# Bias row added earlier on GpSimd; VectorE awaits the root and grows butterfly coefficients in another order

**Profile.** How to read it: one execution, slowest core, us unless ns; L and a number is a source line. 1 busy time by engine, 2 the same in 40 slices (tenths; PEclk the granted TensorE clock), 3 DMA queues, 4 the chain that set the end, 5 groups by cost and what they waited for, 6 DMA issues and landing times.

```text
span 306.5 us, 4827 instructions
## 1 busy us (share of the span) xinstructions
PE 288.3 (94%) x1936; PEld 209.8 (68%) x1936; DVE 241.4 (79%) x352; ACT 198.0 (65%) x305; POOL 42.3 (14%) x32
## 2 busy tenths in 40 slices
PE   7999798998989998999999989899999999998996
PEld 7446465675646875666777889677776676897665
DVE  1647869999998997999799577678887965786792
ACT  5158997757594776867877577476767723495250
POOL 0200000030000004000000999300000002000050
PEclk9999999999999999999999999999999999999999
DMA  7999799797995699999999710668878991600001
GB/s 220 416 432 396 278 369 374 291 390 274 419 351 197 231 391 432 422 382 369 434 386 346 283 80 0 184 225 323 310 274 291 320 328 50 252 1 0 2 0 51
DMA packets 8821, 82.55 MB, mean 269 GB/s; under 512 B 1216, under 2 KB 2048, under 8 KB 3936
## 3 DMA queue, kind: packets, MB, share of 16 engines
q1 hardware_dynamic: 8112, 80.48, 69.0%
q10 hardware_dynamic: 608, 1.37, 1.7%
q0 software_dynamic: 80, 0.41, 0.3%
HBM read 81.86 MB, written 0.39 MB: 268 GB/s over the span
## 4 chain that ended last, share of the span: by engine, by line
PE 58%; DVE 23%; ACT 10%; issue 3%; DMA 3%; POOL 1%; POOLq 0%; ACTq 0%; DVEq 0%
DVE part_lo L1269 12%; PE bank L731 8%; PE bank L733 7%; PE bank L732 7%; PE bank L930 5%; PE bank L735 4%; ACT part_hi L480 4%; DMA ring<-in_stream 3%; PE bank L963 3%; PE bank L742 2%; PE bank L1036 2%; PE bank L1119 2%; PE bank L1133 2%; PE bank L1154 2%; PE bank L748 2%
## 5 line engine op out<-in xcount | busy, mean ns | idle before, releaser
L1269 DVE TENSOR_TENSOR part_lo<-ring,part_hi 128x1024 fp32r<-128x1024 f32 x114 | 135.0, 1220 | 19.7 <-ACT part_hi L480 17.9
L480 ACT CAST part_hi<-ring 128x1024 fp32r<-128x1024 f32 x114 | 116.9, 1049 | 36.3 <-PE bank L733 20.0
L731 PE MATMUL bank<-part_hi,xT_hi 128*96 128x512 f32 x88 | 36.2, 412 | 5.5 <-DVE part_lo L1269 5.5
L733 PE MATMUL bank<-part_hi,xT_lo 128*96 128x512 f32 x88 | 34.7, 394 | 0.0
L732 PE MATMUL bank<-part_lo,xT_hi 128*96 128x512 f32 x88 | 34.5, 392 | 0.0
L731 PEld LDWEIGHTS bank<-part_hi,xT_hi 128*96 128x96 f32 x88 | 14.2, 161 | 15.6 <-DVE part_lo L1269 10.7
L410 POOL TENSOR_TENSOR rstd<-var,minus_half 96x1 f32<-96x1 f32 x3 | 9.9, 3295 | 95.4 <-DVE var L1249 95.4
L731 PE MATMUL bank<-part_hi,z_hi 128*96 128x512 f32 x56 | 22.5, 402 | 0.0
L731 PE MATMUL bank<-part_hi,fm_hi 128*96 128x512 f32 x46 | 19.6, 426 | 3.0 <-DVE part_lo L1269 2.4
L732 PE MATMUL bank<-part_lo,z_hi 128*96 128x512 f32 x56 | 22.1, 394 | 0.0
L733 PE MATMUL bank<-part_hi,z_lo 128*96 128x512 f32 x56 | 22.0, 393 | 0.0
(11 more groups left out here) (226 smaller groups left out, 539.3 us busy)
## 6 DMA issues: line engine op xcount, KB each, us to landing
ring<-in_stream SPq DMA_DIRECT2D x30, 2048.0 KB, 9.2
early<-in_coef SPq DMA_DIRECT2D x4, 992.0 KB, 7.7
ring<-in_stream SPq DMA_DIRECT2D x4, 512.0 KB, 7.1
ring<-in_stream SPq DMA_DIRECT2D x2, 1024.0 KB, 11.3
by_node<-in_ends ACTq DMA_DIRECT2D x1, 1248.0 KB, 9.2
row<-in_rows SPq DMA_DIRECT2D x3, 384.0 KB, 9.1
up_low<-in_coef SPq DMA_DIRECT2D x1, 1024.0 KB, 11.6
up_high<-in_coef SPq DMA_DIRECT2D x1, 1024.0 KB, 11.7
```

The costliest lines, as they stand in the source:

```text
L480: nc.scalar.copy(part_hi[:, n % NSPLIT, :], ring[:, slot_of(i), c * PART:(c + 1) * PART]).then_inc(hi_ready, 1)
L731: nc.tensor.matmul(b, lhs[1][:, tile, :], hi[:, cols], start=start, stop=False)
L733: mm = nc.tensor.matmul(b, lhs[2][:, tile, :], hi[:, cols], start=False, stop=stop)
L1269: nc.vector.tensor_tensor(part_lo[:, n % NSPLIT, :], ring[:, slot_of(i), c * PART:(c + 1) * PART], part_hi[:, n % NSPLIT, :].bitcast(F32), ...
```

**Old kernel.**

| | before |
|---|---|
| time, median of 3 runs | 310.76 us (308.76 to 310.93) |
| profiled execution, its own time | 308.27 us |
| its span | 306.5 us |
| PE busy | 288.3 us (94%) |
| DVE busy | 241.4 us (79%) |
| ACT busy | 198.0 us (65%) |
| POOL busy | 42.3 us (14%) |
| granted TensorE clock | 1.00 |

**Computes.**

```python
# L0 attention: six 1024 x 1024 projections, a mask built from the edge list, softmax, output projection
x = x + attention(layernorm(x)) @ wo.T + bo
# L0 feed-forward: expand to 4096, six low and six high butterfly stages, gelu, butterfly back, contract
h = layernorm(x) @ W_exp + b_exp
for stage in range(12):
    # pairs (a, b) at distance 2**stage
    # na = w00*a + w01*b ; nb = w10*a + w11*b
    ...
```

**Patch.** The DMA of the first bias row is issued behind slab 4 and no longer behind slab 7; GpSimd adds it once the splits of slabs 0 to 4 are done, and no longer once the mask's counts have been read. The coefficients k = 1 are fetched behind slab 13 and no longer behind slab 16. After the variance VectorE waits for GpSimd's root. The three first stages of set k = 0 are grown after three quarters of slab 15, ahead of the expansion's first bias, its fourth stage after that bias; the fifth stage goes in halves after biases 1 and 2 (it was a quarter and three quarters). Set k = 1 begins after bias 3 and no longer after bias 4.

```diff
                 load(i)
-                if i in (7, 19):
-                    bias_row((7, 19).index(i))
+                if i in (4, 19):
+                    bias_row((4, 19).index(i))
                 if i == 11:
                     coef(0)
-                if i == 16:
+                if i == 13:
                     coef(1)
...
             pool.wait_ge(centered1, 2)
-            pool.wait_ge(counts_read, 1)
+            pool.wait_ge(lo_ready, split_no(5, 0))
             add_row(0)
             root(2)
...
             sub_until(15, 0)
             variance(2)
+            dve.wait_ge(rstd_ready, 2)
...
             for n in range(EXP_SLABS):
+                if n == 0:
+                    sub_until(15, 3)
+                    for s in (1, 2, 3):
+                        compose(0, s)
                 sub_until(GNN_SLABS + min(n + 2, EXP_SLABS), 3)
                 dve.wait_ge(exp_turned, n + 1)
                 nc.vector.tensor_tensor(B1[:, 4 * n:4 * n + 4, :],
                                         bank[4 + n % 2][:, 0:4 * T].rearrange("p (k t) -> p k t", t=T),
                                         bexp[:, 4 * n:4 * n + 4, None].broadcast_to([P, 4, T]), ALU.add).then_inc(exp_fm, 1)
-                k = n // 4
-                first = NT // 4 if k == 0 else NT // 2
-                if n % 4 == 0:
+                if n == 0:
+                    compose(0, 4)
+                elif n in (1, 2):
+                    compose(0, 5, slice(0, NT // 2) if n == 1 else slice(NT // 2, NT))
+                elif n == 3:
                     for s in (1, 2, 3):
-                        compose(k, s)
-                elif n % 4 == 1:
-                    compose(k, 4)
-                    compose(k, 5, slice(0, first))
-                elif n == 2:
-                    compose(k, 5, slice(first, NT))
+                        compose(1, s)
+                elif n == 4:
+                    compose(1, 4)
+                elif n == 5:
+                    compose(1, 5, slice(0, NT // 2))
```

**Effect.** The kernel now needs 0.79% less time.

| | before | after |
|---|---|---|
| median of 19 runs each | 310.29 us | 307.23 us |
| ratio after / before, 95% interval | | 0.9921 (0.9893 to 0.9949) |
| profiled execution, its own time | 308.27 us | 306.71 us |
| its span | 306.5 us | 304.9 us |
| PE busy | 288.3 us | 287.9 us |

The interval of the ratio is a gain of 1.6 to 3.3 us. The two traces differ by 1.6 us, which is its low end: the traced execution after, 306.71 us, is the longest of the change's five executions with a granted clock of 1.00 from end to end (305.32 to 306.71 us). In some executions TensorE's granted clock falls behind 265 us (to a mean of 0.85 from 265 to 300 us in four of the eight traces), after everything that the change touches, which adds up to 5 us to a time; so the experiments are read from stages of their traces up to 143 us, where the clock is 1.00 in all of them.

The account below looks back on a forecast made before the run. TensorE, busy 94% of the span, was taken as the bound, shortened only where it idles waiting for VectorE's `part_lo`; 2.0 - 0.7 + 0.4 = 1.7 us off 310.76 gave 309.0 us, range 307.0 to 311.0.

Parts of the forecast that it names:

- run without gaps: From 143 us on TensorE was to run without gaps, so the even pieces and earlier second set bring nothing more.
- The mask, "2.0 us": Attention: moving the bias add from 64.61 us takes 2.07 us off VectorE's mask subtraction; 2.0 us gained.
- VectorE carries the chain to 89 us: Attention: VectorE was taken to carry the chain of waits from the mask subtraction to 89 us.
- TensorE's two waits: Attention, after the mask subtraction: TensorE's waits of 0.98 and 1.27 us can give back the time saved there.
- The collision at 41 us, "0.7 us": Among slab 5's splits: part of the moved 2.42 us add holds up VectorE, whose idle there is small; 0.7 us lost.
- The root, "0.4 us": Expansion: with VectorE waiting the root comes 2.5 us sooner and its later 2.18 us idle goes; net gain 0.4 us.
- the new waiting, 1.3 us: Expansion, after the variance: VectorE's wait for the second root, set against the gain at 1.3 us.
- the growing, 1.5 us: Expansion: three stages of coefficients filling the hole ahead of the next splits, set against the gain at 1.5 us.
- The earlier fetch lies where the DMA engines have room.: Coefficients k = 1 fetched behind slab 13: the DMA engines were said to have room there; no cost was counted.

**Why the forecast held and its two terms did not.**

The prediction was 309.0 us, 1.7 us under before: 1.3 us from the attention (2.0 gained at the mask, 0.7 lost where the add now falls) and 0.4 us from the expansion. Measured were 307.23 against 310.29 us (ratio 0.9921, 0.9893 to 0.9949, or 1.6 to 3.3 us), and 1.6 us between the traces. The direction holds, and the time lies in the stated range of 307.0 to 311.0 us, near its low end. That the 1.6 us of the traces meet the 1.7 us is luck, since two errors cancel: in these traces the attention gave 0.1 us and the expansion 1.49.

**Main cause.** Before, VectorE stood idle for 2.18 us behind the second root, since ScalarE could not go on until GpSimd had the root. The change puts that hole to use: VectorE waits 0.68 us for the root and grows three stages of coefficients for 1.47 us, which then no longer lie between the later slabs. From the variance at the end of the attention to TensorE's fourth transpose of the expansion's result it takes 27.28 us instead of 28.77. All the growing in this stretch takes 5.13 us in either order, so what went is idle time: 2.18 - 0.68 = 1.5 us. With the bias row left as it was, the same stretch took 27.29 us. Behind it both kernels take 162.2 us to the end. TensorE does not run without gaps there, as the prediction had it, but its waits are the same 4.5 us in both.

No single one of the expansion's three edits is needed. Without the wait, the root took 3.96 us again, but the growing still filled the hole, and the stretch was 27.53 us. With the coefficients fetched late, it was 27.26 us. With wait and early fetch but the growing in its old order, it was 27.27 us: the hole was then not filled but closed. Only the wait by itself gave nothing (29.14 us): VectorE came 1.50 us sooner and then waited 1.77 us for slab 17, which lay in the queue behind the coefficients. So the gain is the hole, about 1.5 us, and it can be had by filling or by closing it; closing needs the earlier fetch. The growing with neither wait nor earlier fetch was not tried.

**The mask, "2.0 us".** This step failed. That the add and the mask's subtraction exclude each other is right: the subtraction fell from 2.33 to 0.25 us. The step from there, that VectorE carries the chain to 89 us and TensorE's two waits give all of it back, overlooked the engine just behind VectorE. With the bias row moved alone, VectorE waited 1.20 us for ScalarE, whose copies begin when slab 9 lands, and 0.46 us were left where the mask is added to the scores; the full change had 0.44 us. Of TensorE's two waits the one at 71 us went, the one at 89 us stayed (1.27 us before, 1.32 after). A chain of waits names the last engine and not by how much it is last.

How much is left changes from execution to execution with the landing of slab 9. Four traces have the moved row; slab 9 landed 31.87, 31.84, 30.71 and 30.32 us behind TensorE's wait at 34 us, and 0.44, 0.46, 0.63 and 1.19 us were left at the scores. So the traced pair shows the low end of what the bias row is worth: 0.44 us at the scores, of which 0.17 us went to the earlier fetch behind them and 0.17 us to a later start at 34 us, which leaves the 0.1 us at the variance.

**The collision at 41 us, "0.7 us".** The mechanism was right: the add took 3.12 us there, and the subtraction beside it 2.60 instead of 0.56 us. But VectorE's idle gaps behind it, 0.39, 0.25 and 0.87 us, took most of that up; at the mask VectorE was 0.42 us later than before, and 0.17 us of that was there before the add. The cost is 0.25 us.

**The root, "0.4 us".** The mechanism, that a waiting VectorE shortens the root and its later hole goes, was right; two terms set against it were mis-sized. The first is the new waiting, 1.3 us: the first root's 1.26 us was read as its length alone, but VectorE subtracted beside that one too. Alone it takes 0.56 us, and VectorE waited 0.68 us. The second is the growing, 1.5 us, counted as a cost: it is work taken from later in the same stretch, where it costs as much. With 0.68 us and no cost of growing the sum is 2.18 - 0.68 = 1.5 us, which is what the stretch shows.

The Trainium skill's page "SBUF — State Buffer", section "SBUF: two separate sides", says that a VectorE instruction with two SBUF inputs and a GpSimd instruction that reads SBUF take one shared port pair as an exclusive lock. This trace agrees: 2.33 against 0.25 us for one subtraction, 3.75 against 0.56 us for one root.

**"The earlier fetch lies where the DMA engines have room."** It did not: with it, ScalarE waited 0.82 us for slab 14 at the end of the attention, and from the scores to the variance it took 40.04 us instead of 39.87. The other traces say the same: 40.04, 40.11 and 41.02 us with the earlier fetch, 39.88, 39.88 and 39.92 without it. The 41.02 us is the change without the wait for the root: ScalarE waited 1.83 us for slab 14, and TensorE stood idle for 1.4 us behind it (0.4 in the change). Beside the growing in the hole, the fetch gains nothing.

Still open is how much of the measured time each part gives. With the bias row alone the time fell by 0.6 to 3.4 us (ratio 0.9937, 0.9891 to 0.9982), and five executions against five at the same mean granted clock (0.994) lie 1.6 us apart in their medians, above even the 1.19 us that a trace with an early slab 9 shows at the scores. No trace shows where the rest arises.

**What to carry to other kernels.**

Before an operation is taken off the engine that carries the chain of waits, see how far behind it the next engine runs: the gain ends there. A hole in an engine's program can be filled with its own later work or closed by letting what it waits for come sooner; one of the two is enough, and an engine that gets ahead will ask for its data sooner, so look at what lands next. Here a short operation on GpSimd beside a run of VectorE's subtractions was sized by that run, not by itself.

**What the runs showed of the hardware.**

GpSimd's root of 96 values takes 0.56 us while VectorE waits. Beside VectorE's unbroken runs of subtractions it took 1.26, 3.75 and 4.87 us, and each time ended 0.41 to 0.43 us behind the end of the run: at 10.85 us behind 10.44, at 119.73 behind 119.30, at 299.47 behind 299.06. So in these three places it did not come in between two subtractions that follow each other without a wait. In the change without VectorE's wait for the root, where the run is followed by three multiplications with waits between them (119.47 to 120.94 us), it ended at 120.18 us, inside these.

The third root was left as it is by the change: it still takes 4.87 us, and in the kernel before VectorE waits 0.52 us for it afterwards. Whether a wait ahead of those four subtractions would gain there was not tried.

```profile
9.43 1.01 DVE L1313 TENSOR_TENSOR xT_lo<-xT,xT_hi 128x384 fp32r<-128x384 f32 x2
115.82 3.48 DVE L1269 TENSOR_TENSOR part_lo<-ring,part_hi 128x1024 fp32r<-128x1024 f32 x3
294.44 4.62 DVE L1269 TENSOR_TENSOR part_lo<-ring,part_hi 128x1024 fp32r<-128x1024 f32 x4
294.60 4.87 POOL L410 TENSOR_TENSOR rstd<-var,minus_half 96x1 f32<-96x1 f32 x1 [38.37 <-DVE var L1249]
```

These are rows of the timeline of the kernel before: VectorE beside the first, second and third root, and the third root.
